# Another schedule of projections, copies and loads in two narrow-attention stages

### What does this kernel compute?

```python
def _L3_xattn_ref(Q, K, V, mask, Wq, bq, Wk, bk, Wv, bv, Wo, bo):
    q = (Q @ Wq + bq).reshape(b, sq, H, DHEAD).transpose(0, 2, 1, 3)
    k = (K @ Wk + bk).reshape(b, -1, H, DHEAD).transpose(0, 2, 1, 3)
    v = (V @ Wv + bv).reshape(b, -1, H, DHEAD).transpose(0, 2, 1, 3)
    scores = jnp.einsum('bhqd,bhkd->bhqk', q, k) / np.sqrt(DHEAD)
    scores = jnp.where(mask[:, None] == 0, -jnp.inf, scores)
    attn = jax.nn.softmax(scores, axis=-1)
    out = jnp.einsum('bhqk,bhkd->bhqd', attn, v)
    return out.transpose(0, 2, 1, 3).reshape(b, sq, DM) @ Wo + bo
# L0: the same without mask and without a projection of v (v = context)
x = x + _L0_xattn_ref(ctx_1024, _layernorm(x), ctx_1024, ...)
...
x = x + _L3_xattn_ref(_layernorm(x), ctx_1024, ctx_1024, mask, ...)
```

### What does the change do?

The units get other steps within and ahead of their batch entry: keys at -13 and -12 (before -16 and -12), queries at -11 and -10 (before -29 and -21), maxima at 10 (before 9), turn_n at LAG + 11 (before LAG + 10), out at LAG + 12 (before LAG + 13). The three blocks of values go as two units, of two blocks and of one, at steps 5 and 7, where they were three units at 5, 6 and 11. The context has two buffers where it had three, is loaded at step -24 (before -33), rounded at -17 (before -20) and split at -16 (before -19). The queries of a group are stacked together at -9, where each half had a place of its own at -20 and -12.

```diff
--- before.py
+++ after.py
@@ -608,22 +608,20 @@
     SLOTS = ((HI, HI), (LO, HI), (HI, LO))
     N_STACK = 2 * len(SLOTS) + (2 if mask is not None else 0)
     N_CONST = 2 * (2 if mask is not None else 1)
-    FIRST, LAST = -29, 8 * (B - 1) + LAG + 13
-    K_AT, Q_AT, V_AT, M_AT = (-16, -12), (-29, -21), (5, 6, 11), 9
-    TURN_Y, TURN_N, OUT = LAG + 9, LAG + 10, LAG + 13
+    FIRST, LAST = -14, 8 * (B - 1) + LAG + 12
 
     def units_at(s):
 
         found = [("w", 0, 0)] if s == FIRST and bv is not None else []
         for b in range(B):
             t = s - 8 * b
-            found += [("k", b, K_AT.index(t))] if t in K_AT else []
-            found += [("q", b // GT, Q_AT.index(t))] if t in Q_AT and b % GT == 0 else []
-            found += [("v", b, V_AT.index(t))] if t in V_AT and Wv is not None else []
-            found += [("m", b, 0)] if t == M_AT else []
-            found += [("turn_y", b, 0)] if t == TURN_Y else []
-            found += [("turn_n", b, 0)] if t == TURN_N else []
-            found += [("out", b, 0)] if t == OUT else []
+            found += [("k", b, t + 13)] if t in (-13, -12) else []
+            found += [("q", b // GT, t + 11)] if t in (-11, -10) and b % GT == 0 else []
+            found += [("v", b, (t - 5) // 2)] if t in (5, 7) and Wv is not None else []
+            found += [("m", b, 0)] if t == 10 else []
+            found += [("turn_y", b, 0)] if t == LAG + 9 else []
+            found += [("turn_n", b, 0)] if t == LAG + 11 else []
+            found += [("out", b, 0)] if t == LAG + 12 else []
         return found
 
     order = [unit for s in range(FIRST, LAST + 1) for unit in units_at(s)]
@@ -643,7 +641,7 @@
         bqT = m.sb("bqT", [128, 2])
         bkT = m.sb("bkT", [128, 2])
         bo_bc = m.sb("bo_bc", [S, D])
-        kc = m.sb("kc", [128, 3, DC, SK])
+        kc = m.sb("kc", [128, 2, DC, SK])
         kc16 = m.sb("kc16", [128, 4, 2, DC, SK], F16)
         wk16 = m.sb("wk16", [128, 2, DC, D], F16)
         const = m.sb("const", [2, GW], F16)
@@ -665,7 +663,7 @@
         weights_in, ident_made, bias_scaled = (m.sem(n) for n in ("weights_in", "ident_made", "bias_scaled"))
         const_made, const_in, ones_made = (m.sem(n) for n in ("const_made", "const_in", "ones_made"))
         w_hi, w_split, kc_hi, kc_split = (m.sem(n) for n in ("w_hi", "w_split", "kc_hi", "kc_split"))
-        kc_in = [m.sem(f"kc_in{i}") for i in range(3)]
+        kc_in = [m.sem(f"kc_in{i}") for i in range(2)]
         k_in = [m.sem(f"k_in{i}") for i in range(4)]
         q_in = [m.sem(f"q_in{i}") for i in range(2)]
         m_in = [m.sem(f"m_in{i}") for i in range(2)]
@@ -679,7 +677,7 @@
         n_weights = 6 + (2 if Wv is not None else 0)
 
         def load_context(sp, b):
-            sp.dma_start(kc[:, b % 3, :, :], ctxT[b].rearrange("(c p) s -> p c s", p=128)).then_inc(kc_in[b % 3], 16)
+            sp.dma_start(kc[:, b % 2, :, :], ctxT[b].rearrange("(c p) s -> p c s", p=128)).then_inc(kc_in[b % 2], 16)
 
         def load_values(sp, b):
             sp.dma_start(v_in_sb[:, b % 2, :, :], ctx[b].rearrange("(j p) d -> p j d", p=KP)).then_inc(v_in[b % 2], 16)
@@ -697,7 +695,7 @@
             if mask is not None:
                 for i in range(2):
                     sp.dma_start(mask_raw[i * B:(i + 1) * B, :], mask.rearrange("b o s -> b (o s)")).then_inc(mask_in, 16)
-            for b in range(3):
+            for b in range(2):
                 load_context(sp, b)
             if ctx is not None:
                 for b in range(2):
@@ -752,13 +750,14 @@
                             sp.dma_start(k[64 * r + 48:64 * r + 50, u, :, :],
                                          mask_row[b:2 * B:B, :].unsqueeze(1).to_broadcast([2, NP, SK])).then_inc(k_in[u], 16)
 
-                def stack_queries(g, r):
-                    sp.wait_ge(low_made, raw_number["q", g, r] + 1)
+                def stack_queries(g):
+                    sp.wait_ge(low_made, raw_number["q", g, 1] + 1)
                     if g >= 2:
                         sp.wait_ge(shifted, NP * GT * (g - 1))
-                    for i, (part, _) in enumerate(SLOTS):
-                        sp.dma_start(q[64 * r + 16 * i:64 * r + 16 * i + 16, g % 2, :, :],
-                                     q_parts[:, part, r, :]).then_inc(q_in[g % 2], 16)
+                    for r in range(2):
+                        for i, (part, _) in enumerate(SLOTS):
+                            sp.dma_start(q[64 * r + 16 * i:64 * r + 16 * i + 16, g % 2, :, :],
+                                         q_parts[:, part, r, :]).then_inc(q_in[g % 2], 16)
 
                 def stack_maxima(b):
                     g, t = divmod(b, GT)
@@ -772,13 +771,13 @@
                         t = s - 8 * b
                         if t == -11:
                             stack_keys(b)
-                        if t in (-20, -12) and b % GT == 0:
-                            stack_queries(b // GT, (t + 20) // 8)
+                        if t == -9 and b % GT == 0:
+                            stack_queries(b // GT)
                         if t == -6 and ctx is not None and b >= 2:
                             sp.wait_ge(v_made, b - 1)
                             load_values(sp, b)
-                        if t == -33 and b >= 3:
-                            sp.wait_ge(kc_split, b - 2)
+                        if t == -24 and b >= 2:
+                            sp.wait_ge(kc_split, b - 1)
                             load_context(sp, b)
                         if t == 10:
                             stack_maxima(b)
@@ -803,7 +802,7 @@
 
                 def split_context(b):
                     pool.wait_ge(kc_hi, b + 1)
-                    pool.tensor_tensor(kc16[:, b % 4, LO, :, :], kc[:, b % 3, :, :], kc16[:, b % 4, HI, :, :],
+                    pool.tensor_tensor(kc16[:, b % 4, LO, :, :], kc[:, b % 2, :, :], kc16[:, b % 4, HI, :, :],
                                        ALU.subtract).then_inc(kc_split, 1)
 
                 split_context(0)
@@ -815,7 +814,7 @@
                             split(unit)
                     for b in range(B):
                         t = s - 8 * b
-                        if t == -19 and b >= 1:
+                        if t == -16 and b >= 1:
                             split_context(b)
                         if t == 8 and ctx is not None:
                             pool.wait_ge(v_in[b % 2], 16 * (b // 2 + 1))
@@ -838,10 +837,10 @@
                                    ACT.Exp).then_inc(exp_done, 1)
 
                 def high_context(b):
-                    act.wait_ge(kc_in[b % 3], 16 * (b // 3 + 1))
+                    act.wait_ge(kc_in[b % 2], 16 * (b // 2 + 1))
                     if b >= 4:
-                        act.wait_ge(projected, number[("v", b - 4, 2) if Wv is not None else ("k", b - 4, 1)] + 1)
-                    act.copy(kc16[:, b % 4, HI, :, :], kc[:, b % 3, :, :]).then_inc(kc_hi, 1)
+                        act.wait_ge(projected, number["v" if Wv is not None else "k", b - 4, 1] + 1)
+                    act.copy(kc16[:, b % 4, HI, :, :], kc[:, b % 2, :, :]).then_inc(kc_hi, 1)
 
                 def take_y(b):
                     act.wait_ge(weighed, 4 * b + 4)
@@ -860,9 +859,11 @@
                         act.activation(raw[:, n % 2, 0:width], p_bank[:, 0:width], ACT.Identity,
                                        bias=bias[:, c:c + 1], scale=by).then_inc(emptied, 1)
                     elif kind == "v":
+                        blocks = (2, 1)[c]
                         if b >= 2:
                             act.wait_ge(weighed, 4 * (b - 1))
-                        act.mul(values[:, b % 2, c, :, 0:HD], p_bank[0:KP, 0:D].rearrange("p (h d) -> p h d", d=HD),
+                        act.mul(values[:, b % 2, 2 * c:2 * c + blocks, :, 0:HD],
+                                p_bank[0:KP, 0:blocks * D].rearrange("p (j h d) -> p j h d", h=H, d=HD),
                                 1.0 / WS).then_inc(emptied, 1)
                     elif kind == "m":
                         if b >= 2:
@@ -880,7 +881,7 @@
                 act.wait_ge(ones_made, 1)
                 for s in steps:
                     for b in range(1, B):
-                        if s == 8 * b - 20:
+                        if s == 8 * b - 17:
                             high_context(b)
                     p = s - LAG
                     if 0 <= p < NPAIR:
@@ -933,7 +934,7 @@
                     if 0 <= s < NPAIR:
                         maximum(s)
                     for b in range(B):
-                        if s == 8 * b + 7:
+                        if s == 8 * b + 8:
                             split_maxima(b)
                     for kind, b, _ in units_at(s):
                         if kind == "w":
@@ -991,7 +992,7 @@
                         if ctx is not None:
                             pe.wait_ge(v_made, b + 1)
                         else:
-                            pe.wait_ge(emptied, number["v", b, 2] + 1)
```

(11 more changed lines are left out.)

### What did one profiled run look like?

One profiled execution on the slowest core, in us unless ns is written; L12 is line 12 of the kernel. 1 busy time (PEld: TensorE's weight loads), 2 busy tenths in 40 slices (PEclk: granted clock), 3 DMA queues, 4 the chain that ended last, 5 costly groups with the idle time before them and its releaser, 6 DMA issues. The chain is left out here.

```text
span 2640.4 us, 62412 instructions
## 1 busy us (share of the span) xinstructions
PE 2208.6 (84%) x23896; PEld 1460.3 (55%) x23896; DVE 1561.2 (59%) x3648; ACT 1375.1 (52%) x2919; POOL 954.2 (36%) x1066
## 2 busy tenths in 40 slices
PE   4989399599999999868589999999974992899756
PEld 2556255377777777636356666666652551566533
DVE  3666672566665665456766666666665644555463
ACT  2666363355555555334366666666653652566543
POOL 3443222254444544313323233233313742443043
PEclk8999599799999999959799999999986996999967
DMA  5663361300000000010200000000023215333133
GB/s 121 118 115 65 112 212 35 121 17 10 14 14 14 8 14 2 2 33 1 92 8 14 9 14 10 13 14 8 2 69 101 72 57 119 91 74 74 31 106 107
DMA packets 118579, 139.57 MB, mean 53 GB/s; under 512 B 15072, under 2 KB 107184, under 8 KB 118288
## 3 DMA queue, kind: packets, MB, share of 16 engines
q1 hardware_dynamic: 110900, 115.39, 17.0%
q0 software_dynamic: 7392, 20.19, 2.5%
HBM read 93.25 MB, written 17.47 MB: 42 GB/s over the span
## 5 line engine op out<-in xcount | busy, mean ns | idle before, releaser
L899 DVE TENSOR_REDUCE a_mx<-a_pair 112x2 f32<-112x750 f32 x256 | 238.0, 936 | 191.5 <-PE a_pair L968 191.5
L1207 POOL TENSOR_TENSOR a_kp<-a_kp 125x512 f16<-125x512 f32 x192 | 217.6, 1158 | 259.4 <-ACT a_kp L1298 259.4
L308 POOL TENSOR_SCALAR a_P<-a_P,a_inv 112x375 f32<-112x375 f32 x256 | 148.4, 593 | 447.5 <-DVE a_inv L435 447.5
L430 DVE CUSTOM_DVE_ANT_0 a_masked<-a_s,a_mask_add 112x375 f32<-112x375 f32 x256 | 130.1, 546 | 156.2 <-PE a_s L556 156.2
L837 ACT ACTIVATE a_PT<-a_pair 125x672 f32<-125x672 f32 x256 | 186.2, 730 | 66.6 <-PE a_pair L980 61.9
L346 ACT ACTIVATE a_P<-a_masked,a_least 112x375 f32<-112x375 f32 x256 | 153.5, 601 | 81.7 <-DVE a_least L430 81.7
L520 PE MATMUL a_p<-a_kc,a_wk 128*128 128x375 f16 x768 | 147.9, 329 | 21.2 <-DVE a_k L460 10.2
L1341 DVE SCALAR_TENSOR_TENSOR a_k<-a_p,a_k 128x375 f16<-128x375 f32 x128 | 69.3, 547 | 139.2 <-ACT a_k L1254 139.2
L534 PE MATMUL a_p<-a_wv,a_kc 128*125 128x512 f16 x576 | 142.4, 383 | 10.5 <-DVE a_k L460 10.4
L1298 ACT CAST a_kp<-a_kp 125x512 f16<-125x512 f32 x192 | 110.4, 617 | 76.4 <-DVE a_kp L1360 76.4
L1440 PE MATMUL a_p<-a_kc,a_wk 128*128 128x375 f16 x768 | 142.2, 326 | 5.4 <-POOL a_kc L1199 5.4
(11 more groups left out here) (420 smaller groups left out, 5258.8 us busy)
## 6 DMA issues: line engine op xcount, KB each, us to landing
a_kc<-in_ctxT SPq DMA_DIRECT2D x64, 375.0 KB, 4.1
a_k<-a_k_parts SPq DMA_DIRECT2D x192, 93.8 KB
w_stage<-in_L_ffn_W SPq DMA_DIRECT2D x32, 512.0 KB
w_stage<-in_L_ffn_ew SPq DMA_DIRECT2D x16, 512.0 KB, 6.6
w_stage<-expert_rows SPq DMA_DIRECT2D x16, 448.0 KB, 7.6
a_v_in_sb<-in_ctx SPq DMA_DIRECT2D x16, 375.0 KB
a_q<-a_q_parts SPq DMA_DIRECT2D x48, 112.0 KB, 3.7
w_stage<-in_L_ffn_W SPq DMA_DIRECT2D x16, 256.0 KB, 3.9
```

The costliest lines, as they stand in the source:

```text
L308: pool.tensor_scalar(P[:, p % 4, r, :], P[:, p % 4, r, :], inv[:, p % 4, r:r + 1], 1.0, ALU.mult, ALU.mult).then_inc(P_done, 1)
L430: dve.tensor_tensor_reduce(masked[:, p % 2, r, :], s_bank[0:S, r, 0:SK], mask_add[:, b % 2, :], 1.0, 3e38, ALU.add, ALU.min, least[:, p % ...
L899: dve.tensor_reduce(mx[:, b % 2, 2 * pair:2 * pair + 2], pair_bank[slot["score", p]][0:S, :, 0:SK], AX.X, ALU.max).then_inc(max_done, 1)
L1207: pool.tensor_tensor(kp16[:, LO, j, hf, r, :, :].rearrange("p c m -> p (c m)"), kp[:, n % 4, :], kp16[:, HI, j, hf, r, :, :].rearrange("p ...
```

### How long did it take before?

| | |
|---|---|
| median of 3 runs | 2645.28 us (2642.36 to 2645.94) |
| profiled execution, its time | 2642.36 us |
| profiled execution, its span | 2640.4 us |
| busy share of the span | PE 84%, PEld 55%, DVE 59%, ACT 52%, POOL 36% |
| first narrow attention, from the first score to the end | about 48 to 285 us |
| last narrow attention, the same | about 2240 to 2515 us |

### What did the forecast say?

TensorE was taken to set the pace in both narrow-attention stages, with every engine's work unchanged. Terms -10 + 14 + 8 + 4 gave +16 us on 2645, so 2661 us, 8 in 10 between 2634 and 2688.

### Faster or slower?

New time over old: 1.0147, so slower.

The changed kernel takes 2682.10 us (median of 4 runs, 2681.24 to 2683.76) against 2644.71 us: 37 us slower, ratio 1.0147 with a 95% interval of 1.0135 to 1.0160.

What follows compares the result with a forecast made beforehand.

Steps and rivals of the forecast that it cites:

- the late maxima: First stage: maxima reach the queries one step later, about half of 16 batches stall 1 to 2 us each: +14 us.
- small units on light steps: Even steps without weighing hold the smallest units, so next scores wait for VectorE's reduction: 0.2 us, twice a batch, +8 us.
- the removed wait: Second stage: values at steps 5 and 7 no longer wait for the normalising VectorE, one bank handover fewer per batch: -10 us.
- the head: Start of each stage: third context comes later and queries are stacked last; +2 us per stage, +4 us.

### Why the prediction had the direction and missed the size

The prediction summed four terms, -10 + 14 + 8 + 4, to 16 us slower. Measured were 37 us slower. The direction was right, and the size was not. Of the four terms the late maxima failed as a step, the term for small units on light steps was too small, the removed wait paid 5 to 8 us and not 10, the head cost 6.7 us for 4; and the drains, 12.5 us, had no term at all. In the profiled executions the two stages grew by 42.6 us together: 23.2 between first and last score, 12.5 in the drains, 6.7 in the heads, and the rest is rounding. (The head of a stage runs from its first transposes to the first score, the drain from the last score to the next phase. A steady batch entry is eight steps without a query projection, away from both ends; light steps are those without weighing.)

Two of its products do not come out as written, either. 0.2 us twice a batch entry in 32 entries is 12.8 us and not 8. And if 8 of 16 entries stall, of which 3 did before, 5 more at 1 to 2 us make 5 to 10 us and not 14. The two slips nearly cancel.

The main cause is the fit of the steps that the change broke. Keys with context, and maxima with turn_n (the second transposition of y) and output, stood before so that they fit one another: no two of these units in one step, the three long ones (output and both keys, 1.1 us each) on the even steps, which do no weighing. The change moves both groups. With both groups put back, and queries and values left as changed, the kernel took 2652.3 us, 30 of the 37 us less. With keys and context alone put back it took 2683.5 us, with maxima, turn_n and output alone 2680.4 us, against 2682.1 us of the changed kernel: put back alone, neither group gives back more than 2 us. The 30 us are 10.5 us in the drains and 19.4 us between first and last score. The drains come back with maxima, turn_n and output alone (10.7 us), but the scores then take 8.2 us longer; the 19.4 us come only with both. The cost takes another form each time.

- In the changed kernel, output and first keys stand on weighing steps (2.32 and 2.78 us), the steps between hold too little, and TensorE, three banks ahead at most, waits for VectorE's 0.94 us reductions: 16.9 us in 47 waits against 7.5 us in 11. The steady batch entry goes from 11.22 to 12.55 us in the first stage and from 14.24 to 14.74 us in the last, where the values alone had brought it down to 13.97.
- With keys and context back, keys and turn_n meet in one step: 14.8 us of waits for ScalarE's copy.
- With maxima, turn_n and output back, VectorE's split of the maxima meets GpSimd's split of the context: 0.93 us for an instruction of 0.17 us, and TensorE's waits for VectorE's reductions come to 30.5 us in 36.

That uneven steps cost time by themselves is shown once more on the kernel before: with one key projection per batch entry moved from a light step to a weighing step, in the first stage alone, it took 2656.6 us against 2645.5 (ratio 1.0034). A steady batch entry grew from 11.22 to 12.42 us. 0.67 us of that are in the two steps themselves, with a wait of 0.61 us for the reduction; the rest is a wait for GpSimd's split of the context. In the changed kernel the keys' steps and the times of the context were moved together, and no run takes them apart.

Point by point:

**The removed wait, predicted -10 us.** The prediction took the 11.7 us that the values waited for the normalisation in the last stage as gained. The wait did go. The values alone, changed on the kernel before, gained 5 us (2640.3 against 2645.5 us; 8 us by the ratio of 0.9968, with an interval of 4 to 13 us, so that 10 is not ruled out). The steady batch entry of the last stage fell by 0.27 us (14.24 to 13.97) and not by 0.83, since the second unit now waits 6.1 us in all for the copy of turn_n; only entries with a query projection gained the 0.83 us (16.74 to 15.91). A wait that is removed is paid out only as far as nothing else stands in the place to which the unit moves.

**The late maxima, predicted +14 us.** This step failed. It read a stall of 3.00 us before the transposed scores, in wait for the transfer of the maxima, and took one step less of slack for more of them. The waits for that transfer were 7.9 us before and 7.7 us after: twice as many, half as long. And with the maxima alone put back by one step, the kernel took 2727.4 us, 45 us more. They then meet the output in one step (14.5 us of waits for its addition), their split meets GpSimd's split of the context, and the mean granted clock of 85 to 245 us falls from 0.98 to 0.87. How the 45 us divide among these was not measured. What the late maxima cost is seen only in the last stage's drain, which is 33.1 us with the maxima alone put back and 36.6 us without. The last stage's end in the changed kernel:

```profile
2521.04 0.38 PE L981 MATMUL a_pair<-a_q,a_k 52*125 52x112 f16 x6 [1.49 <-DMA a_q<-a_mT]
...
2525.71 0.64 PE L1046 MATMUL a_p<-all_ident,a_yn 112*128 112x112 f32 x2
...
2528.05 2.05 PE L1049 MATMUL a_p<-a_wo,a_yT 128*112 128x256 f32 x4
```

TensorE waits 1.49 us, and some 2 us after it the granted clock falls to its lower level (1.2 GHz): turn_n takes 0.64 us for 0.41, the output 2.05 us for 1.12. That is 11 us behind the last score; before, and with the maxima alone put back, the clock falls some 20 us behind it. That this one wait brings the fall about is not shown, as other waits stand near it. The drain's stretch had a mean clock of 0.94 before and 0.75 after:

```profile
2478.00:2502.00 24.00, 16.91 (x312) 11.70 (x311) 4.05 (x12) 12.97 (x23) 0.00 (x0) 0.94 0.01 3
```

```profile
2512.00:2542.00 30.00, 22.13 (x315) 14.79 (x313) 5.18 (x15) 12.87 (x23) 0.00 (x0) 0.75 0.01 2
```

The two drains together grew by 12.5 us, and the prediction had nothing for them. With maxima, turn_n and output put back they shrank by 10.7 us. Which of the three does it in the first stage is open: with the maxima alone back its drain stayed at 38.1 us (37.9 in the changed kernel).

**Small units on light steps, predicted +8 us.** Small units on the steps without weighing were to let TensorE run into VectorE's reductions. The mechanism is right and the term too small. Idle time before the transposed scores, put down to the reductions, grew by 9.4 us (7.5 to 16.9), near the guess. But the term looked at the light steps alone. What left them, output and first keys, went to the heavy ones, and the lengths of steps show it where the idle time does not: 1.33 us a steady batch entry in the first stage, 0.5 us in the last (0.77 against the 13.97 us with the values alone changed). From the first to the last score the stages grew by 12.1 and 11.1 us.

**The head, predicted +4 us.** It was put down to a later context and to queries stacked last, and came out at 3.5 us in the first stage and 3.2 us in the last. The wait for the context did not grow (13.9 us before, 11.2 after); the wait for the queries' transfers is new, at 3.0 us in two waits. The first rows of TensorE behind the transposes in the first stage, before and after:

```profile
26.89 1.74 PE L1023 MATMUL a_p<-all_XT,a_wq 128*128 128x448 f32 x4 [1.53 <-PEq L42]
```

```profile
29.45 2.04 PE L1020 MATMUL a_p<-a_kc,a_wk 128*128 128x375 f16 x6 [4.60 <-DVE a_wk L927]
```

Queries need no split weights and began while those of the keys were made; keys first wait 4.60 us for VectorE. With the queries alone put back the first stage's head was 2.8 us shorter. In the last stage this wait for VectorE is not there, and its later head stays open: two kernels with that head as before took 33.8 and 34.9 us for it, against 32.2 before and 35.4 after. In the one with 34.9 us, the second projection of the queries took 3.35 us where it took 1.77 before, so a part of the 3.2 us can be the clock. The time with the queries alone put back was 2675.7 us, with runs from 2673.2 to 2684.8.

**Not in the prediction: pairs of queries.** Both projections of a group now fall in one batch entry, and the second waits 0.8 us for the normalisation. A pair adds 5.7 us to steady batch entries in the first stage (16.84 + 13.97 less twice 12.55), 3.8 us before (twice 13.14 less twice 11.22). With the queries alone put back, two projections in two entries cost 5.0 us there (twice 15.05 less twice 12.55), so the pairing itself is worth 0.7 us a pair in this schedule.

### What carries over to other kernels?

Where engines walk through a common list of steps, work it as a table before moving anything: for each step what every engine has in it, and which units share a bank in the same step. The cost is that of the whole table; a group of units that is put elsewhere, or put back, pays only together with those it was fitted to, so undoing parts one by one can show no cause at all.

Put the long units on the steps in which the limiting engine has least else to do, and read the result from step lengths (start to start of the same instruction). TensorE's idle time grew by 6.3 us in the first stage (58.2 to 64.5), where the stage grew by 22.8.

In a ramp at either end, order first what depends on least, and look at the clock: behind a wait of 1.5 us in the drain it fell to its lower level, and turn_n and the output alone took 1.2 us longer there.

### What did the runs show of the hardware that was not expected?

GpSimd can hold up a small operation of VectorE for many times its length. In batch entries with queries of the changed kernel, three GpSimd instructions run back to back, and a VectorE instruction on 16 columns that begins behind the first ends with the last:

```profile
150.68 0.76 POOL L828 TENSOR_TENSOR all_X<-all_X,a_bo_bc 112x256 f32<-112x256 f32 x1
...
150.89 2.82 DVE L908 SCALAR_TENSOR_TENSOR a_m<-a_mx,a_m 112x16 f16<-112x16 f32 x1
...
151.38 0.82 POOL L823 COPY a_values<-a_v_in_sb 125x768 f32<-125x768 f32 x1
...
152.16 1.51 POOL L805 TENSOR_TENSOR a_kc<-a_kc 128x750 f16<-128x750 f32 x1
```

It takes 2.82 us where it took 0.17, three times in this stage. The Trainium skill (SBUF — State Buffer, Who interferes with whom) says that a VectorE instruction with two inputs in SBUF contends with a GpSimd instruction that reads SBUF, and that the port pair they share is an exclusive lock. The trace agrees for this instruction, which has two such inputs, and adds that it was not let in between three GpSimd instructions. That is not so every time: with the maxima put back alone, the same instruction, begun beside a GpSimd instruction of 1.04 us, took 0.92 us and ended with it, though another followed at once. What decides is not shown.

The same section says that a VectorE instruction with at most one SBUF input, outside the modes that use both ports, doesn't contend, and counts `tensor_scalar` among those that can enter such a mode. The first half of the split of maxima (L906) is a `tensor_scalar` with one input. With the maxima put back alone it took up to 1.61 us beside GpSimd's split of the context where it takes 0.17 alone; whether it ran in such a mode no run here shows.
